# Merged embedding, and routing tile by tile with a fixed queue region per expert

**Trace summary.** One profiled execution on the slowest core, in us unless ns is written; L12 is line 12 of the kernel. 1 busy time (PEld: TensorE's weight loads), 2 busy tenths in 40 slices (PEclk: granted clock), 3 DMA queues, 4 the chain that ended last, 5 costly groups with the idle time before them and its releaser, 6 DMA issues. The chain is left out here.

```text
span 2055.7 us, 70412 instructions
## 1 busy us (share of the span) xinstructions
PE 1746.0 (85%) x29603; PEld 1114.4 (54%) x29604; DVE 1267.6 (62%) x2568; ACT 1083.7 (53%) x1956; POOL 1061.2 (52%) x836
## 2 busy tenths in 40 slices
PE   5659977018999993299999999999999999999967
PEld 4437755017888882055555555555555555555545
DVE  6977769315454645755656656566565656656568
ACT  3336652114444532346666666666666666665444
POOL 4523332540000004567777777777777777777511
PEclk9879998559999996599999999999999999999979
DMA  3253010133222213210000000000000000000001
GB/s 117 85 196 132 2 48 1 63 114 124 82 82 87 87 42 100 67 35 29 3 29 3 29 28 3 28 3 28 3 29 29 3 28 3 28 3 3 3 17 48
DMA packets 40988, 94.61 MB, mean 46 GB/s; under 512 B 5836, under 2 KB 23504, under 8 KB 38674
## 3 DMA queue, kind: packets, MB, share of 16 engines
q1 hardware_dynamic: 35556, 77.45, 10.9%
q0 software_dynamic: 4736, 12.85, 2.0%
q10 hardware_dynamic: 432, 0.39, 0.1%
HBM read 58.76 MB, written 31.92 MB: 44 GB/s over the span
## 5 line engine op out<-in xcount | busy, mean ns | idle before, releaser
L1687 PE MATMUL ps_kv<-layer_w_pair,pair 128*128 128x512 f16 x2304 | 546.1, 380 | 0.0
L1617 DVE SCALAR_TENSOR_TENSOR kv<-ps_kv,kv_b 128x512 f32<-128x512 f32 x384 | 265.4, 691 | 381.2 <-PE ps_kv L1687 366.0
L1514 POOL TENSOR_TENSOR kv_pair<-kv,kv_pair 128x1024 f16<-128x1024 f32 x192 | 410.0, 2136 | 136.1 <-ACT kv_pair L1555 136.0
L1687 PEld LDWEIGHTS ps_kv<-layer_w_pair,pair 128*128 128x128 f16 x2304 | 209.5, 98 | 227.1 <-issue 0.9
L1525 POOL TENSOR_TENSOR outer_pair<-outer,outer_pair 128x1024 f16<-128x1024 f32 x96 | 205.0, 2136 | 129.4 <-ACT outer_pair L1585 129.4
L1555 ACT ACTIVATE kv_pair<-kv 128x1024 f16<-128x1024 f32 x192 | 200.9, 1047 | 128.6 <-DVE kv L1617 128.6
L1585 ACT ACTIVATE outer_pair<-outer 128x1024 f16<-128x1024 f32 x96 | 101.5, 1057 | 230.6 <-DVE outer L1636 230.6
L132 PE MATMUL ps_q_or_x<-pair,layer_w_pair 128*128 128x392 f16 x1152 | 213.5, 334 | 7.2 <-PEq L1212 7.2
L132 PE MATMUL ps_q_or_x<-y_pair,layer_w_pair 128*128 128x392 f16 x1152 | 209.6, 332 | 1.4 <-DVE state L1644 1.2
L1252 POOL MEMSET ident_f<- 128x128 f32 x1 | 0.2, 205 | 344.0 <-POOLq L1025 344.0
L132 PEld LDWEIGHTS ps_q_or_x<-pair,layer_w_pair 128*128 128x128 f16 x1152 | 111.1, 97 | 102.4 <-DVE layer_w_pair L1391 7.6
(11 more groups left out here) (252 smaller groups left out, 2901.3 us busy)
## 6 DMA issues: line engine op xcount, KB each, us to landing
queue<-zeros SPq DMA_DIRECT2D x21, 512.0 KB, 5.8
patches<-in_patches_dram SPq DMA_DIRECT2D x25, 384.0 KB, 3.0
layer_w_raw<-in_qkv_w_dram SPq DMA_DIRECT2D x12, 768.0 KB, 4.2
expert_w_raw<-in_in_w_dram SPq DMA_DIRECT2D x8, 1024.0 KB, 4.8
expert_w_raw<-in_out_w_dram SPq DMA_DIRECT2D x8, 1024.0 KB, 7.4
x_tile<-queue SPq DMA_DIRECT2D x28, 256.0 KB, 2.7
answers<-y_tile SPq DMA_DIRECT2D x27, 256.0 KB, 2.2
answers<-zeros SPq DMA_DIRECT2D x8, 512.0 KB, 5.7
```

Of the source, the lines that this page charges most:

```text
L1514: pool.tensor_tensor(kv_pair[:, parity, j, LO], kv[:, j], kv_pair[:, parity, j, HI], ALU.subtract).then_inc(kv_split, 1)
L1617: dve.scalar_tensor_tensor(kv[:, j, p % BATCH, :], ps_kv[:, p % 2, :], 1.0 / WS, kv_b[:, s, :], ALU.mult, ALU.add).then_inc(kv_copied, 1)
L1687: mm = pe.matmul(ps_kv[:, p % 2, :], x, w_qkv[:, b, m, D:3 * D], start=(n == 0), stop=(n == len(terms) - 1))
```

**Starting point.**

- median of 3 runs: 2058.04 us (2056.94 to 2058.27)
- the profiled execution: 2057.41 us, span 2055.7 us
- instructions: 70412
- TensorE matmul busy: 1746.0 us (85%)
- VectorE busy: 1267.6 us (62%)
- ScalarE busy: 1083.7 us (53%)
- GpSimd busy: 1061.2 us (52%)
- mean granted clock of TensorE: 0.929 of full speed

**Task.**

```python
h = tok(x)                                  # patches @ W.T + b
h = h + attn(layernorm(h), ...)             # attn norms once more (with norm_w, norm_b), attends over channels, and adds its own input
h = h + ffn(layernorm(h), ...)              # 8 experts, each token goes to its best two
# ffn:
gate_logits = x @ W_gate
top_w, top_idx = top_k(gate_logits, 2)
top_w = softmax(top_w)
out = sum over the two chosen experts of top_w * (gelu(x @ W_in[e] + b_in[e]) @ W_out[e] + b_out[e])
```

**Change tried.** The embedding loop is unrolled. The embedding stays in PSUM (four tiles held); the two norms are merged: one statistics pass over the embedding, from which both standard deviations follow, one pass for the residual and one on ScalarE for the normed rows. norm_w and norm_b go into the weights and bias of the attention, which are prepared during the embedding (`attention_constants`); likewise the projection's weights during the attention (`route_constants`) and the first expert's during routing.

In routing, each expert has a fixed region of 13 tiles of 256 rows in the queue, so that a row's place is known from the rank alone. Ranks are accumulated in PSUM, tile by tile, in the projection loop, and each tile's rows are sent as soon as they have places. The gate is computed in fp32 rather than in pairs. A table, made at the end, maps the experts' tiles to those of the queue; the answers keep the old, dense order. The queue, and its clearing, grow from 41 cleared tiles to 106.

```diff
+SCORE = 1.0 / float(np.sqrt(TOK))
+DEEP, HELD = 3, 4
...
+REGION = MOST_OF_ONE * ROWS
+ROW_TILES = EXPERTS * MOST_OF_ONE + 2
+TABLE = QUEUE_TILES
...
+def attention_constants(nc, ctx, d):
...
+    def scalar(act, j):
+        if j == 4:
+            act.wait_ge(loaded, 80)
+            for n, (part, factor) in enumerate(PARTS):
+                act.activation(norm_ws[:, n, :], norm_w[:, :], ACT.Copy, scale=factor).then_inc(scaled, 1)
+            act.wait_ge(scaled, 2)
+        if 4 <= j < 4 + DC:
+            k = j - 4
+            for n, (part, factor) in enumerate(PARTS):
...
+    def tensor(pe, j):
+        if j != 8:
+            return
+        pe.wait_ge(spread, DC)
+        for out, part in ((c.ps_b[0:33, :], slice(0, 2 * D)), (c.ps_v[0:33, 0:D], slice(2 * D, 3 * D))):
+            for k in range(DC):
+                mm = pe.matmul(out, norm_bs[:, k, :], w_raw[:, k, part], start=(k == 0), stop=(k == DC - 1))
+        mm.then_inc(summed, 1)
+
+    c.sync, c.scalar, c.vector, c.tensor = sync, scalar, vector, tensor
...
+            def load(t):
+                if t >= DEEP:
+                    sp.wait_ge(patches_split, t - DEEP + 1)
+                sp.dma_start(patches[:, t % DEEP, :, :].rearrange("p c t -> p (c t)"),
+                             d["patches"][t]).then_inc(patches_loaded[t % DEEP], 16)
+
+            sp.dma_start(w_raw[:, 0:HALF, :], d["tok_w"][:, 0:HALF, :]).then_inc(w_loaded[0], 16)
+            load(0)
+            sp.dma_start(w_raw[:, HALF:FC, :], d["tok_w"][:, HALF:FC, :]).then_inc(w_loaded[1], 16)
+            load(1)
+            load(2)
+            ahead.sync(sp)
+            for t in range(3, TILES):
+                load(t)
...
+
+            def root(t):
                 act.wait_ge(h_known, t + 1)
-                act.activation(std[:, s:s + 1], mean_var[:, s, 1:2], ACT.Sqrt, bias=eps[:, 0:1]).then_inc(std_made, 1)
...
+                                         scale=(1.0, 1.0 + EPS)[k])
...
+            def norm(t):
+                if t >= 2:
+                    act.wait_ge(transposed, t - 1)
+                wait_apart(act, residual_made, t + 1, passed)
+                act.activation(n0[:, t % 2, :], held(t), ACT.Identity, bias=shift[:, t % 2, 1:2],
+                               scale=rstd[:, t % 2, 1:2]).then_inc(n0_made, 1)
...
+                               ps_t[:, t % 2, 0:D].rearrange("p (c t) -> p c t", c=DC), ACT.Copy).then_inc(t_hi, 1)
+
+            act.wait_ge(consts_loaded, 32)
+            act.wait_ge(bias_zeroed, 1)
+            act.activation(bias_rows[0:1, :], bias_raw[0:1, :], ACT.Copy, scale=WS)
+            act.activation(bias_hi[32:33, :], bias_raw[32:33, :], ACT.Copy, scale=WS).then_inc(bias_rounded, 1)
+            w_hi_(0)
+            hi(0)
+            w_hi_(1)
+            hi(1)
+            act.wait_ge(ident_made, 5)
+            for j in steps(0, 4):
+                if j + 2 < TILES:
+                    hi(j + 2)
+                if 0 <= j - 1 < TILES:
+                    root(j - 1)
+                if 0 <= j - 2 < TILES:
+                    norm(j - 2)
+                if 0 <= j - 4 < TILES:
+                    out_hi(j - 4)
+                ahead.scalar(act, j)
...
-            def lo(t, s):
+            pool.memset(eps[:, 0:1], EPS * WS * WS).then_inc(ident_made, 1)
+            pool.memset(eps[:, 1:2], EPS * EPS * WS * WS).then_inc(ident_made, 1)
+
+            for t in range(TILES):
                 pool.wait_ge(patches_hi, t + 1)
-                pool.tensor_tensor(patches_pair[:, s, LO, :, :], patches[:, s, :, :], patches_pair[:, s, HI, :, :],
+                pool.tensor_tensor(patches_pair[:, t % DEEP, LO, :, :], patches[:, t % DEEP, :, :], patches_pair[:, t % DEEP, HI, :, :],
                                    ALU.subtract).then_inc(patches_split, 1)
-
...
+            def h_stats(t):
+                dve.wait_ge(embedded, t + 1)
+                dve.bn_stats(stats[:, t % 2, :], held(t)).then_inc(h_summed, 1)
+
+            def h_mean_var(t):
                 wait_apart(dve, h_summed, t + 1, passed)
-                dve.bn_aggr(mean_var[:, s, :], stats[:, s, :]).then_inc(h_known, 1)
...
+            def invert(t):
+                if t >= 2:
+                    dve.wait_ge(n0_made, t - 1)
...
+            def shifts(t):
                 dve.wait_ge(rstd_made, t + 1)
-                if later(t):
-                    dve.wait_ge(residual_made, t - 1)
-                    dve.wait_ge(n0_made, t - 1)
-                dve.tensor_scalar(x0[:, s:s + 1, :], residual[:, bass.ds(t, 1), :], mean_var[:, s, 0:1], rstd[:, s:s + 1],
-                                  ALU.subtract, ALU.mult).then_inc(x0_made, 1)
...
+            def update(t):
+                dve.wait_ge(shift_made, 2 * t + 2)
+                dve.tensor_scalar(residual[:, t, :], held(t), grow[:, t % 2:t % 2 + 1], shift[:, t % 2, 0:1],
+                                  ALU.mult, ALU.add).then_inc(residual_made, 1)
+
+            def out_lo(t):
                 dve.wait_ge(t_hi, t + 1)
-                dve.tensor_tensor(normed_t[:, LO, :, bass.ds(t * P, P)],
-                                  ps_t[:, s, 0:D].rearrange("p (c t) -> p c t", c=DC),
-                                  normed_t[:, HI, :, bass.ds(t * P, P)], ALU.subtract).then_inc(t_split, 1)
-
-            skewed(dve, TILES, (0, make_h), (1, invert), (2, invert2), (0, h_stats), (2, norm2), (1, norm), (5, out_lo),
-                   (1, x0_stats), (0, h_mean_var), (2, times_w), (1, x0_mean_var), (2, plus_b))
...
+            for j in steps(1, 5):
+                if 0 <= j - 5 < TILES:
+                    out_lo(j - 5)
+                if 0 <= j - 1 < TILES:
+                    h_stats(j - 1)
+                if 0 <= j - 2 < TILES:
+                    invert(j - 2)
+                if 0 <= j - 1 < TILES:
+                    h_mean_var(j - 1)
+                if 0 <= j - 2 < TILES:
+                    shifts(j - 2)
+                    update(j - 2)
+                ahead.vector(dve, j)
...
+            def embed(t):
+                pe.wait_ge(patches_split, t + 1)
+                if t >= HELD:
+                    pe.wait_ge(n0_made, t - HELD + 1)
+                pe.matmul(held(t), ones[:, :], bias_rows[:, :], start=True, stop=False)
+                for c in range(FC):
+                    if t == 0 and c % HALF == 0:
+                        pe.wait_ge(w_split, c // HALF + 1)
+                    for a, b in ((HI, HI), (HI, LO), (LO, HI)):
+                        mm = pe.matmul(held(t), patches_pair[:, t % DEEP, a, c, :], w_pair[:, b, c, :], start=False,
+                                       stop=c == FC - 1 and a == LO)
+                mm.then_inc(embedded, 1)
+
+            def turn(t):
+                pe.wait_ge(n0_made, t + 1)
+                if t >= 2:
+                    pe.wait_ge(t_split, t - 1)
                 for c in range(DC):
-                    mm = pe.transpose(ps_t[:, s, c * P:(c + 1) * P], n1[:, s, c * P:(c + 1) * P], ident[:, :])
+                    mm = pe.transpose(ps_t[:, t % 2, c * P:(c + 1) * P], n0[:, t % 2, c * P:(c + 1) * P], ident[:, :])
                 mm.then_inc(transposed, 1)
 
...
+            for j in steps(0, 3):
+                if j < TILES:
+                    embed(j)
+                if 0 <= j - 3 < TILES:
+                    turn(j - 3)
+                ahead.tensor(pe, j)
+
...
-            for rows, first, last in ((queue_rows, 0, EXPERT_TILES + 1), (answer_rows, SURE_TILES, EXPERT_TILES)):
+            for rows, first, last in ((queue_rows, 0, ROW_TILES), (answer_rows, SURE_TILES, EXPERT_TILES)):
                 for g in range(first * ROWS // ZERO_PART, -(-last * ROWS // ZERO_PART)):
                     sp.dma_start(rows[g], zeros[:, :]).then_inc(cleared, 16)
...
+def route_constants(nc, ctx, d, keep):
...
+    def scalar(act, j):
+        if j == 6:
+            act.wait_ge(loaded, 64)
+            act.activation(c.w_pair[:, HI, :, :], w_raw[:, :, :], ACT.Copy, scale=WS).then_inc(w_hi, 1)
+        if j == 8:
+            act.wait_ge(zeroed, 1)
...
+        def at(j, lag):
+            return 0 <= j - lag < TILES
...
             ahead.gpsimd(pool)
-            pool.wait_ge(chain, ROUTED)
-            pool.wait_ge(x1_kept, TILES)
-            for k in range(TOP):
-                for t in range(TILES):
-                    rows = min(P, N - t * P)
-                    pool.indirect_dma_start(queue[:, :], bass.IndirectOffsetOnAxis(places[0:rows, k, t:t + 1], 0),
-                                            x1[0:rows, t, :], None).then_inc(scattered, 16)
+
+            for t in range(TILES):
+                pool.wait_ge(placed, t + 1)
+                for k in range(TOP):
+                    pool.indirect_dma_start(queue[:, :], bass.IndirectOffsetOnAxis(queued[0:rows_of(t), t, k:k + 1], 0),
+                                            x1[0:rows_of(t), t, :], None).then_inc(scattered, 16)
             pool.wait_ge(scattered, 16 * TOP * TILES)
...
```

(204 more changed lines are left out.)

535 lines of the change are left out of this document (229 added, 306 removed).

**Outcome.**

| | before | after |
|---|---|---|
| median | 2057.78 us (2056.94 to 2058.27, 4 runs) | 1972.67 us (1971.68 to 1975.93, 4 runs) |
| profiled execution | 2057.41 us, span 2055.7 | 1971.68 us, span 1969.9 |
| instructions | 70412 | 69664 |
| mean granted clock | 0.929 | 0.938 |

The account below looks back on a forecast made before the run. VectorE was taken to pace the embedding, a chain of VectorE and TensorE the routing loop, after which row sends held the experts. 2058 - 43 (embedding) - 46 (routing) + 1 (zero fill) gave 1970 us, range 1942 to 2003.

Parts of the forecast that it names:

- The embedding: 43 forecast: Embedding stage: it ends earlier, so attention's first matmul comes near 96 instead of 138.88 us, 43 us saved.
- VectorE's step as 1.8 us: Embedding loop: VectorE's remaining passes, about four wide ones of 0.41 us beside small ones, take some 1.8 us a tile.
- 0.9 of ScalarE: Embedding loop: 0.9 us added per tile because VectorE's first pass waits for ScalarE's last copy; 2.8 us a tile.
- The count of wide passes: Embedding loop: of VectorE's twelve passes per tile about four wide ones remain (statistics, update, low half), 0.41 us each.
- the stage's end near 93 us: Embedding stage: with start, tail and the prepared weights it ends near 93 us.
- The routing: 46 forecast: Routing: preparation 3 us shorter, loop 90, end chain 9, hand-over 1; experts' load near 401 instead of 447.26, 46 saved.
- the sends fit under the loop: Routing loop: the 50 row sends, 1.04 us each, move under the loop; two per tile, 2.6 us, fit.
- rank, projection and VectorE's step form one chain: Routing loop: rank waits for VectorE's last mark, projection stands behind rank, VectorE's next step behind projection; some 3.4 us.
- 1.3 of TensorE: Routing loop: TensorE's part of a step, 1.3 us, added to VectorE's 2.0 for some 3.4 us.
- VectorE's 2.0: Routing loop: VectorE's part of a step, 2.0 us of some 3.4.
- 90 were written: Routing loop: its whole length was forecast as 90 us, slower than before.
- The zero fill: 1 forecast as lost: Attention: the larger zero fill under it may lose 1 us.

**Why the prediction was right, and where its terms were off.**

**Main cause.** The kernel got 85 us faster (2057.8 to 1972.7) by two things. VectorE's time on a tile of the embedding fell from the whole step to 1.8 us, so that a step takes 2.77 us in place of some 4.7, and the attention begins at 91.6 in place of 138.9 us: with the new embedding alone, in the kernel before, the time was 2007.9 us, and with eight passes put back on VectorE, in the changed kernel, 2016.1. And the 50 row sends run beside the routing loop: with the sends held back until the loop's end the time was 2033.0 us (one run), 60 more, and the experts' first load came 59.1 us later. Against that stands the routing loop, which grew from 60.2 to 102.1 us.

**The embedding: 43 forecast, 47.3 in the trace.** The forecast took VectorE's step as 1.8 us, and added 0.9 of ScalarE, since the first pass of a step waits for ScalarE's last copy; 2.8 us a tile was measured as 2.77: 1.78 of VectorE, 0.83 of ScalarE and 0.16 of hand-overs. The count of wide passes was off, three are left and not about four, but not their sum. With the waiting pass moved to the end of the step, the later steps fell to 2.30 us and the attention began 6.5 us earlier. This mechanism is shown. What the forecast did not see is where 1.3 of VectorE's 4.7 us came from: one of the old norm passes, 0.40 us long alone, took 1.3 to 1.9 us beside GpSimd's subtraction of 1.64 us and ended with it. The sum did not need this, since it counted the passes that stay; no run removed that stretch alone. The 4 us more lie in the start and tail: the forecast put the stage's end near 93 us, of which 70 are the 25 steps, and it came at 89.3; the hand-over to the attention, put at 3, took 2.3 (9.2 before).

**The routing: 46 forecast, 33.4 in the trace.** That the sends fit under the loop was right: it took 102.1 us with them and 102.0 without. That rank, projection and VectorE's step form one chain was right as well: with the projection called ahead of rank the loop took 70.3 us, and the kernel 1945.1. Mis-sized was one term, the "1.3 of TensorE" in a step of 3.4. It measured 1.95, at a granted clock of 0.50 in nearly the whole loop; with VectorE's 2.0, forecast rightly, and 0.1 of hand-overs the step was 4.0. With 63 matmuls added that nobody reads, the clock was 1.00 in the 30 us from 300 on, rank and projection took 1.1 there, and the step 3.16, near the forecast. So the loop took 102 us where 90 were written, and these 12 us are nearly all that the routing missed.

TensorE had waited 4.3 us for the preparation ahead of the loop, and its clock read 0.50 in the loop's first 3 us; it read 0.50 again from 10 us on, while the engine stood about 1 us in every step for VectorE's mark of a tile's two best experts. The Trainium skill, in "TensorE: Matmul & The Clock Gate", section "What's actually happening", calls the throttled state the default, which activity releases. The trace agrees in that added matmuls did release it: 0.52 on the mean of the loop without them, 0.89 with them.

**The zero fill: 1 forecast as lost, 0.2 measured.** The attention took 159.8 us with the large fill, 159.6 before, and 160.0 in the kernel with the new embedding and the small fill.

**Not forecast:** experts, gather and layers came out 5.3 us shorter, and the cause is open. From TensorE's first transpose in the expert stage to its first in the gather took 346.7 us before and 343.9 after. Five other traces with the new routing have 344.3 to 345.9, and the one with the new embedding and the old routing has 350.2, so that these 3 us may belong to the new routing; no run tests it. With the new embedding alone the time fell by 52.1 us, 5 more than the embedding's own 47, which leaves open that it has a part too. These 5.3 us, and the embedding's 4, made up for most of the 13 us that the routing gave less than forecast: that the total came within 3 us of 1970 is luck, since its two large terms were off by 4 and 13 us in opposite directions.

**What to carry to other kernels.**

Where a loop passes through several engines, write down for each engine what its first call of a step waits for, and follow the waits until they close: the sum of that ring is the step, whatever the busy shares say, and exchanging two calls of one engine can open it (the loop went from 102 to 70 us by calling the projection ahead of rank). Price a pass by its duration where it stands: a norm pass of 0.40 us held VectorE for 1.7 beside GpSimd. Price TensorE's part of such a ring at the lower clock unless the trace shows that the stage holds the higher one. Work that has to be done anyway, such as sends, is to be laid beside a loop that waits: here it cost the loop nothing and saved 59 us.

**What the runs showed of the hardware.**

- TensorE was busy 74.6 of 102.1 us in the routing loop, in steps of 4.0 us with a gap of about 1 us in each, and was granted 0.50 from 10 us after the loop's start to its end. The loop before also began at 0.50, but had 0.78 on its mean, busy 42.4 of 60.2 us. Why these two differ was not settled.
- More matmuls made the loop faster: 63 of them, 128x512, took it from 102.1 to 86.5 us, and the kernel from 1972.7 to 1963.1.
- 50 indirect sends of GpSimd, 1.07 us each, beside a loop of matmuls and VectorE passes did not lengthen it: 102.1 us with them, 102.0 without.
- VectorE's norm pass of 128x256 fp32 took 0.40 us alone and 1.3 to 1.9 us where it met GpSimd's subtraction of 128x768 (1.64 us), with which it then ended. The merged kernel's update, which reads PSUM, took 0.54 us in every tile, beside that subtraction or not.
